# A decoder layer in which the rows are transposed and gated inside the latent attention loop, the shared expert's up products are unsplit fp32, and the experts' results are added by DMA to a copy of the rows

### What is the reference?

```python
x = _layernorm(x + local_attention(x))      # (64, 64, 256), 16 heads of 128, window mask
x = _layernorm(x + latent_attention(x, ctx))  # 16 heads, latent width 64
x = _layernorm(x + mixture(x))

# mixture: E = 16 experts, K = 2, width D = 256, inner I = 176, CAP = 128 rows an expert, 4096 tokens
logits = xt @ gate_w.T
scores = jnp.sqrt(jax.nn.softplus(logits))
_, idx = jax.lax.top_k(scores + gate_b, K)
w = jnp.take_along_axis(scores, idx, axis=1); w = w / jnp.sum(w, axis=1, keepdims=True)
onehot = jax.nn.one_hot(idx.reshape(-1), E, dtype=jnp.int32)
pos = jnp.sum(onehot * (jnp.cumsum(onehot, axis=0) - 1), axis=1)
valid = pos < CAP
out = jnp.einsum('eci,edi->ecd', silu(buf @ W1) * (buf @ W3), W2)   # buf: the valid rows by expert
y = (out[e, posc] * (w.reshape(-1) * valid)[:, None]).reshape(T, K, D).sum(axis=1)
shared = (silu(xt @ Ws1.T) * (xt @ Ws3.T)) @ Ws2.T
return y + shared
```

### What was edited?

In the local attention, a product of 512 columns (both parts of the weights) becomes two of 256 into the same half of a bank, and one addition of two goes; both remaining additions stand ahead of `mixed_lo(s, 0)`. ScalarE does `mixed_hi(s, 1)` sooner.

```diff
                     k = (HS * half + 2 * hp + e) * KC + c
                     start = half == 0 and j % (2 * KC) == 0 and hp == 0
                     stop = half == STEPS - 1 and j % (2 * KC) == 2 * KC - 1 and hp == HP - 1
-                    pe.matmul(ps_out[:, p, :, :], mix_hi[:, j % RING, hp, :], wvo[:, k, :, :],
-                              start=start, stop=False)
+                    pe.matmul(ps_out[:, p, 0, :], mix_hi[:, j % RING, hp, :], wvo[:, k, 0, :], start=start, stop=False)
+                    pe.matmul(ps_out[:, p, 0, :], mix_hi[:, j % RING, hp, :], wvo[:, k, 1, :], start=False, stop=False)
                     last = pe.matmul(ps_out[:, p, 0, :], mix_lo[:, j % RING, hp, :], wvo[:, k, 0, :],
                                      start=False, stop=stop)
                 last.then_inc(proj_done, 1)
...
             def residual(unit, p, first):
 
-                n = PAIRS * unit + p + 1
                 if p == 0:
                     dve.wait_ge(xr_in, 16 * (unit + 1))
                     dve.wait_ge(proj_done, STEPS * JOBS * (unit + 1))
                     if not first:
                         dve.wait_ge(stored, 16 * unit)
-                dve.tensor_tensor(y[:, p, :], ps_out[:, p, 0, :], x_res[:, p, :], ALU.add).then_inc(left_added, 1)
-                dve.wait_ge(left_added, n)
-                dve.tensor_tensor(y[:, p, :], ps_out[:, p, 1, :], y[:, p, :], ALU.add).then_inc(right_added, 1)
+                dve.tensor_tensor(y[:, p, :], ps_out[:, p, 0, :], x_res[:, p, :], ALU.add).then_inc(x_added, 1)
...
                 probs_lo(s, 0)
-                mixed_lo(s, 0)
                 if behind:
                     residual(unit - 1, 0, first=isinstance(unit, int) and unit == 1)
+                    residual(unit - 1, 1, first=False)
+                mixed_lo(s, 0)
                 mixed_lo(s, 1)
                 probs_lo(s, 1)
                 for j in range(2, JOBS):
                     mixed_lo(s, j)
-                    if behind and j == 2:
-                        residual(unit - 1, 1, first=False)
                     if behind and j in (3, 4):
```

```diff
+            def turn_rows(u):
+
+                pe.wait_ge(y_done, PAIRS * (u + 1))
+                for c in range(KC):
+                    for p in range(PAIRS):
+                        k = (c * PAIRS + p) * P
+                        last = pe.transpose(ps_front[:, 0, k:k + P], yn[:, p, c * P:(c + 1) * P], ident[:, :])
+                last.then_inc(yT_filled, 1)
+
+            def gate_products(u):
+
+                pe.wait_ge(yT_lo_done, u + 1)
+                if isinstance(u, int) and u:
+                    pe.wait_ge(logits_copied, u)
+                for p in range(PAIRS):
+                    some = slice(p * P, (p + 1) * P)
+                    dst = ps_front[:, 1, p * 2 * EXPERTS:(p + 1) * 2 * EXPERTS].rearrange("p (w e) -> p w e", w=2)
+                    for c in range(KC):
+                        pe.matmul(dst, turned[:, 0, c, some], gate[:, c, :, :], start=(c == 0), stop=False)
+                        last = pe.matmul(dst[:, 0, :], turned[:, 1, c, some], gate[:, c, 0, :],
+                                         start=False, stop=(c == KC - 1))
+                last.then_inc(logits_filled, 1)
+
...
+            def project(s, unit, half, gated=False):
 
                 for j in range(2):
+                    if gated and j == 1:
+                        pe.wait_ge(logits_copied, unit - LAG + 1)
                     if half == 0 and j == 0:
...
             def first_half(u, first=False):
 
                 s = u * STEPS
+                behind = not (isinstance(u, int) and u < LAG)
                 scores(s)
+                if behind:
+                    turn_rows(u - LAG)
                 turn(s - 1, 1)
                 output(s - 2, u - 1, 0, first)
-                project(s + 1, u, 1)
+                if behind:
+                    gate_products(u - LAG)
+                project(s + 1, u, 1, behind)
                 mix(s - 1, u - 1, 1)
...
+            def rows_hi(u):
+                act.wait_ge(yT_filled, u + 1)
+                nc.scalar.activation(turned[:, 0, :, :], ps_front[:, 0, :], ACT.Copy)
+                nc.scalar.activation(yT[:, :, bass.ds(u * UNIT, UNIT)], ps_front[:, 0, :], ACT.Copy).then_inc(yT_hi_done, 1)
+
+            def copy_logits(u):
+                act.wait_ge(logits_filled, u + 1)
+                act.sem_inc(logits_seen, 1)
+                nc.scalar.activation(logits[:, bass.ds(u * PAIRS, PAIRS), :, :], ps_front[:, 1, 0:4 * EXPERTS],
+                                     ACT.Copy).then_inc(logits_copied, 1)
...
+            def rows_lo(u):
+                dve.wait_ge(yT_hi_done, u + 1)
+                dve.tensor_tensor(turned[:, 1, :, :], ps_front[:, 0, :].rearrange("p (c t) -> p c t", c=KC),
+                                  turned[:, 0, :, :].bitcast(F32), ALU.subtract).then_inc(yT_lo_done, 1)
 
...
             def normalise(unit):
                 for p in range(PAIRS):
                     dve.wait_ge(rstd_done, PAIRS * unit + p + 1)
-                    dve.scalar_tensor_tensor(y_all[:, PAIRS * unit + p, :], y[:, p, :], mean_var[:, p, 0:1],
+                    if p == 0 and not (isinstance(unit, int) and unit == 0):
+                        dve.wait_ge(stored, 32 * unit)
+                        dve.wait_ge(yT_filled, unit)
+                    dve.scalar_tensor_tensor(yn[:, p, :], y[:, p, :], mean_var[:, p, 0:1],
                                              rstd[:, p, 0:1].to_broadcast([P, DIM]), ALU.subtract, ALU.mult) \
                         .then_inc(y_done, 1)
 
...
             def store(u):
                 sp.wait_ge(y_done, PAIRS * (u + 1))
-                sp.dma_start(out_pairs[:, bass.ds(u * PAIRS, PAIRS), :], y_all[:, bass.ds(u * PAIRS, PAIRS), :]) \
-                    .then_inc(stored, 16)
+                for rows in (out_pairs, out_too_pairs):
+                    sp.dma_start(rows[:, bass.ds(u * PAIRS, PAIRS), :], yn).then_inc(stored, 16)
 
             for n in range(2):
```

```diff
-            def turn_group(g):
-
-                if g >= 2:
-                    pe.wait_ge(xT_lo_done, g - 1)
-                for c in range(KC):
-                    for t in range(GROUP):
-                        last = pe.transpose(banks[:, 2 * (g % 2) + c, t * P:(t + 1) * P],
-                                            y_all[:, GROUP * g + t, c * P:(c + 1) * P], ident[:, :])
-                last.then_inc(x_filled, 1)
-
-            def logits(g):
-                pe.wait_ge(xT_lo_done, g + 1)
-                for n in range(GROUP * g, GROUP * (g + 1)):
-                    some = slice(n * P, (n + 1) * P)
+            def up(g):
+
+                for j in range(3):
+                    if g >= 2:
+                        pe.wait_ge(h_done, 2 * (g - 1))
                     for c in range(KC):
-                        pe.matmul(ps_logit[:, n, :, :], xT[:, 0, c, some], gate[:, c, :, :], start=(c == 0), stop=False)
-                        last = pe.matmul(ps_logit[:, n, 0, :], xT[:, 1, c, some], gate[:, c, 0, :],
-                                         start=False, stop=(c == KC - 1))
-                last.then_inc(logits_filled, 1)
-
-            def up(g):
-
-                some = slice(BLOCK * g, BLOCK * (g + 1))
-                for j in range(3):
-                    if g:
-
-                        if j == 0:
-                            pe.wait_ge(g_acted, 2 * g - 1)
-                        else:
-                            pe.wait_ge(h_done, 2 * g - 2 + j)
-                    n = 0
-                    for c in range(KC):
-                        for part, v in ((0, 0), (1, 0), (0, 1)):
-                            last = pe.matmul(banks[:, j, :], w_up[:, part, c, j, :], xT[:, v, c, some],
-                                             start=(n == 0), stop=(n == 3 * KC - 1))
-                            n += 1
+                        last = pe.matmul(up_bank(g, j), w_full[:, c, j, :], xT[:, c, BLOCK * g:BLOCK * (g + 1)],
+                                         start=(c == 0), stop=(c == KC - 1))
                     last.then_inc(up_filled, 1)
 
             def down(g):
 
-                pe.wait_ge(h_done, 2 * g + 2)
                 for i in range(2):
-                    if g:
-                        pe.wait_ge(shared_added, 2 * g - 1 + i)
+                    if g >= ROUND:
+                        pe.wait_ge(all_added, 2 * (g - ROUND) + i + 1)
                     for k in range(2):
-                        t = 2 * i + k
+                        some = slice(BLOCK * g + (2 * i + k) * P, BLOCK * g + (2 * i + k + 1) * P)
                         for c in range(2):
-                            last = pe.matmul(banks[:, 3 + i, k * DIM:(k + 1) * DIM], h_sh[g % 2][:, c, t * P:(t + 1) * P],
+                            last = pe.matmul(down_bank(g, i)[:, k * DIM:(k + 1) * DIM], h_sh[:, c, some],
```

(168 more changed lines are left out.)

372 lines of the change are left out of this document (158 added, 214 removed).

### Where does the old version spend its time?

The page is one execution under the profiler, slowest core; times in us unless marked ns, Lnnn a source line. Parts: engine busy times, 40 slices in busy tenths (PEclk is TensorE's granted clock), DMA queues, the critical chain, the costliest instruction groups (busy, mean ns, idle before and its releaser), DMA issues. The chain is left out here.

```text
span 1618.8 us, 36054 instructions
## 1 busy us (share of the span) xinstructions
PE 1484.4 (92%) x13972; PEld 1371.1 (85%) x13972; DVE 957.5 (59%) x1747; ACT 790.8 (49%) x1352; POOL 372.3 (23%) x418
## 2 busy tenths in 40 slices
PE   7999999999999999999999998789999999799850
PEld 6999999999999998998999997579999998788630
DVE  4555555555555545555555555169999998345318
ACT  4564464464464465465465464155555555231214
POOL 1110110110110110110110110044554553106447
PEclk9999999999999999999999998699999999579985
DMA  6101101101101101101101001622222221200467
GB/s 218 43 1 33 32 0 32 32 0 32 32 0 32 32 0 32 32 0 32 32 0 32 26 0 40 181 83 72 71 71 71 71 71 41 73 1 1 137 196 244
DMA packets 96621, 86.47 MB, mean 53 GB/s; under 512 B 17296, under 2 KB 94528, under 8 KB 96576
## 3 DMA queue, kind: packets, MB, share of 16 engines
q1 hardware_dynamic: 95040, 81.65, 17.3%
q0 software_dynamic: 1536, 4.20, 0.8%
HBM read 62.76 MB, written 23.07 MB: 53 GB/s over the span
## 5 line engine op out<-in xcount | busy, mean ns | idle before, releaser
L373 PE MATMUL a_ps_out<-a_wvo,a_mix_hi 128*128 128x512 f32 x1024 | 370.6, 397 | 0.8
L615 DVE TENSOR_TENSOR a_mix_lo<-a_ps_mix,a_mix_hi 128x512 fp32r<-128x512 f32 x256 | 175.4, 690 | 227.7 <-ACT a_mix_hi L494 226.7
L419 PE MATMUL a_ps_qk<-a_xT_hi,a_wqk_hi 128*128 128x256 f32 x1024 | 297.7, 291 | 2.4 <-POOL a_xT_lo L289 2.3
L419 PE MATMUL a_ps_qk<-a_xT_hi,a_wqk_lo 128*128 128x256 f32 x1024 | 289.4, 283 | 0.0
L419 PE MATMUL a_ps_qk<-a_xT_lo,a_wqk_hi 128*128 128x256 f32 x1024 | 289.0, 282 | 0.0
L375 PE MATMUL a_ps_out<-a_wvo,a_mix_lo 128*128 128x256 f32 x1024 | 288.4, 282 | 0.0
L466 ACT ACTIVATE carried<-a_ps_qk 128x512 f32<-128x512 f32 x256 | 152.8, 597 | 256.4 <-PE a_ps_qk L419 253.7
L494 ACT ACTIVATE a_mix_hi<-a_ps_mix 128x512 fp32r<-128x512 f32 x256 | 152.4, 595 | 188.7 <-PE a_ps_mix L359 188.7
L373 PEld LDWEIGHTS a_ps_out<-a_wvo,a_mix_hi 128*128 128x128 f32 x1024 | 193.2, 189 | 40.8 <-DVE a_y_and_res L627 3.6
L297 POOL TENSOR_TENSOR a_x_hl<-carried,a_x_hl 64x1024 fp32r<-64x1024 f32 x32 | 77.2, 2411 | 539.9 <-ACT a_x_hl L508 539.8
L419 PEld LDWEIGHTS a_ps_qk<-a_xT_hi,a_wqk_hi 128*128 128x128 f32 x1024 | 195.5, 191 | 4.9 <-issue 2.6
(11 more groups left out here) (259 smaller groups left out, 3075.7 us busy)
## 6 DMA issues: line engine op xcount, KB each, us to landing
carried<-x SPq DMA_DIRECT2D x32, 256.0 KB, 4.0
results<-l_zeros SPq DMA_DIRECT2D x16, 512.0 KB, 3.7
m_xT<-results SPq DMA_DIRECT2D x16, 512.0 KB, 8.8
a_xT_raw<-xT SPq DMA_DIRECT2D x16, 256.0 KB, 3.8
a_y_and_res<-x SPq DMA_DIRECT2D x16, 256.0 KB, 2.7
x<-a_y_and_res SPq DMA_DIRECT2D x16, 256.0 KB, 2.2
l_x_nat<-x SPq DMA_DIRECT2D x16, 256.0 KB, 3.0
l_x_res<-x SPq DMA_DIRECT2D x16, 256.0 KB, 2.8
```

Source lines behind the costliest of these rows:

```text
L373: pe.matmul(ps_out[:, p, :, :], mix_hi[:, j % RING, hp, :], wvo[:, k, :, :], start=start, stop=False)
L419: last = pe.matmul(dst, w, v[:, c, :], start=(n == 0), stop=(n == 3 * KC - 1))
L615: dve.tensor_tensor(lo, src, hi, ALU.subtract).then_inc(mix_lo_done, 1)
```

### What were the times without the change?

| what | value |
|---|---|
| the profiled execution's own time / its span | 1620.51 / 1618.8 us |
| 60 to 1020 us (local attention) | TensorE busy 937.98 of 960 us, granted clock 0.99 |
| 1400 to 1420 us (rows turned, gate products) | TensorE busy 20.00 of 20 us, granted clock 0.50 |
| 1540 to 1560 us (experts) | TensorE busy 15.41 of 20 us, granted clock 1.00 |
| 1580 to 1600 us (end) | TensorE 0, VectorE 19.58, GpSimd 18.81 of 20 us |

### What was expected?

TensorE was taken to bound the latent loop, and TensorE at half clock, then the routing chain, the mixture's front. Terms of -54 + 23 + 14 - 5 = -22 us led to 1600 us, range 1574 to 1626.

### What happened to the run time?

Faster: a run takes 1.7% less time than it did.

The changed kernel takes 1593.12 us (median of four executions, 1590.36 to 1599.35), the kernel before 1621.4 us beside it. The ratio is 0.9831, with a 95% interval from 0.9801 to 0.9861: about 27 us, or 1.7%, faster. The profiled executions have spans of 1618.8 and 1588.6 us, a difference of 30.2 us, and four marks that both traces have split it into five stretches. The attention's mark is the start of the first of the last two residual additions.

A forecast was written before the change was run, and what follows sets the result against it.

The forecast's parts named there:

- The front: Mixture's start to the plan's copy: turning, gate products and shared products leave the path, up products fit beside routing; -54 us.
- The latent loop: Latent loop: four transposes and eight small gate products added a unit, 1.3 us each, sixteen units and the tail; +23 us.
- The attention: Attention loop: a product of 512 columns becomes two of 256, at no cost; 0 us.
- The experts: Experts' sends: each waits for the one before, 4.3 us an expert instead of 3.4; +14 us.
- The end: Kernel's end: VectorE drops adding choice two, its 128x4 operation waits less, down products come beside it; -5 us.
- The rival: Experts and end: accumulating sends over 6 us, TensorE at half clock, down products 7 us a group; 1640 us, slower 0.15.

### Why was the prediction right, and which of its terms were not?

**The outcome, and its main cause.** The forecast was 1600 us, and faster; 1593.12 us came, against 1621.4 us before. Changes of whole times below are by the ratio to the kernel before, taken beside each. The kernel is faster because the stretch from the mixture's start to the routing plan fell from 116.4 to 73.2 us. Before, TensorE turned all rows and made all gate products there, 41.9 us long (1388.4 to 1430.3 us), at a granted clock that was 0.50 from 1400 to 1420 us, and the routing waited for the last of them; from there to the plan it took another 74.5 us, with split up products and down products beside it. After, the whole stretch takes 73.2 us. So the 41.9 us went, and the lighter load beside the routing gave next to nothing, for the reason under the front below. The change puts that work into the latent loop, where TensorE is at full clock: eight gate products cost 0.81 us there, against 1.7 us. With the gate products put back to the mixture's start, in an unsplit form of the same length, the latent block shrank by 13.1 us, the front (from the mixture's start to the plan) grew by 25.5 us, and the kernel took 1607.19 us, some 11 us more. The turning of the rows, about a third of the 41.9 us, was not put back by itself.

**The front (forecast -54 us, measured -43.2).** The argument was that the fp32 up products, 42 us at full clock, fit beside a routing chain of 60 to 65 us. The price of the products was right: in a run with another order 36 instructions, two to a product, took 15.72 us without a gap, so 0.87 us for a product of 512 columns, as forecast. True fp32 makes four passes through the array, says the Trainium skill ("FP8 and Floating Point Precision", TensorE Precision Notes). The trace agrees: 0.87 us are 3.8 times the 0.23 us from the start of a 512-column fp32r product to the start of the product behind it in the attention before. "Fit beside" failed. TensorE makes the up products of a group once VectorE has gated the group two before; VectorE stood behind one-hots that wait for TensorE's plan products; so each waited for the other, with TensorE idle 4.11, 3.62 and 1.68 us, and a granted clock of 0.75 from 1420 to 1440 us. With the same instructions in that other order, all up products ahead of the plan products and all gating ahead of most one-hots, the stretch took 60.5 us, inside the 60 to 65 of the forecast, and the kernel 1585.76 us, some 11 us less.

**The latent loop (forecast +23 us, measured +13.6).** The cost of one unit was right: 0.81 us for gate products (0.85 forecast) and 0.45 us for turning. It was multiplied by sixteen, and two things were left out. Three units are turned in the drain, where TensorE has waits anyway (before, 3.46 us ahead of one set of transposes), so they may cost less there; that is argued and not shown. And the block's borders moved: its first products came 12.1 us after the attention in place of 13.9, and from the end of the last normalisation to the mixture's first piece it takes 5.1 us in place of 3.0. What these rows give together (13 units of 1.26 us, +2.1, -1.8) is 16.7 us. The 3.1 us to the measured figure lie within what the block varies by: in five more executions with this block unchanged it took 385.0 to 388.7 us, so +14.0 to +17.7 us. In all of them the term stays below the 23 us.

**The attention (forecast 0, measured -15.4).** This step failed. The forecast looked at the product of 512 columns becoming two of 256, found no price, and passed over the order of ScalarE, which the diff also changed. TensorE had waited 14.2 us in 30 steps for the low part of the mixed rows, and that low part waits for ScalarE's high part; with ScalarE's instructions for the first two jobs (`mixed_hi`) each one copy for the next step sooner, 1.2 us are left. With that order alone put back, the wait was 16.0 us and the kernel took 1607.31 us, some 12 us more. With the wide product and its second addition put back and the order kept, the wait stayed at 1.2 us and the attention ended at 1004.5 us, inside the 1002.0 to 1006.0 us of five executions without that edit. The wait was to be seen in the profile of before, 16.3 us in the costliest groups, released by `a_mix_lo`.

**The experts (forecast +14 us, measured +27.1).** The mechanism was right, the size was not: a pace of 4.3 us a send was forecast against 3.4, and it was 4.81 against 3.27. The forecast took the transfer's 2.42 us from a plain write. An adding one takes 3.8 us from the start of its issue to its landing, 1.59 us of it GpSimd's issue; a plain one in the same chain took 2.7 and 0.99 us. And 13 of the 16 sends waited for a landing; the gathers that GpSimd issues behind the sends were held up with them, and TensorE waited 19.8 us for gathered rows, 1.8 us before. The rest of the stretch is that the first send starts 15.1 us behind the plan's copy (12.7 before) and that the last one lands 1.5 us later: 23.1 + 2.4 + 1.5 us make the 27. With plain writes in the same chain, which leave the addition out, the kernel took 1576.45 us; with adding sends to four copies, so that they overlap, but with three of the copies left out of the output, 1572.39 us: undoing either half of the cause takes back 19 or 20 us, without what a correct kernel would have to add for it. The wait can't simply be dropped: an accumulating DMA reads its destination and writes it later, and another write in between is lost, says the Trainium skill ("DMA: Bandwidth & Descriptors", Rules for kernel authors). No run here had two additions to the same rows under way, so none shows that loss.

**The end (forecast -5 us, measured -12.2).** VectorE's operation on 128x4 values fell from 1261 to 166 ns in the mean, over eight groups, as GpSimd's big addition beside it went; a group took VectorE 4.7 us before and 3.3 after, and the eight together 8.3 us less. The forecast named that operation, but took it for a small part. That GpSimd's addition was what held it is read from the trace before: the operation ended when the addition did (1585.06 and 1585.04 us), and took 0.17 us in the last group, with no addition beside it. No run changed this alone. The other 4.0 us lie between the last landing and VectorE's first addition.

**The rival.** The slower outcome needed sends of over 6 us and a TensorE at half clock behind them. The sends took 4.81 us. The clock did fall among the experts, to 0.73 from 1460 to 1480 us and 0.83 from 1500 to 1520 us. But the down products, which were to set the end at 7 us a group, did not: half were done while the last sends landed, and the other four groups took 16.07 us, 4.0 us a group, ahead of VectorE.

The five misses happened to offset each other: the front and the experts came out 24 us worse than forecast, the attention, the loop and the end 32 us better. That the total came closer than its parts is luck.

### What carries over to other kernels?

Look at what a stage starts with: here small products that everything waited for stood there, with VectorE busy only 4.77 of 20 us and TensorE at its lower clock, and the same products inside a dense loop cost half (0.81 us in place of 1.7 for eight). When engines hand work to each other in both directions, put what the slower one needs ahead of what only feeds back, and look for the wait in the profile before pricing the instructions: two moved instructions of ScalarE gave 12 us, one order of TensorE and VectorE 11 us. A chain of adding DMAs to one buffer costs issue, transfer and landing for each link, 4.81 us here; four buffers in turn let them overlap, at 3.49 us each. What summing the buffers at the end would cost was not measured.

### What did the runs show of the hardware that was not expected?

- In the run with the gate products at the mixture's start, TensorE ran 128 products of 16 columns back to back (27.47 of 28.00 us busy), and the granted clock stayed at 0.50, the 1.2 GHz level. TensorE had stood idle for 4.08 us shortly before. Over the 12 us behind them, in products of 512 columns, it was 0.88.
- An indirect DMA that adds 128 rows of 1 KB takes GpSimd 1.59 us to issue and lands 3.8 us after the start of the issue, the plain write 0.99 and 2.7 us. With up to four adding ones under way the median to landing was 4.5 us.
- In the attention, one product of 512 columns and two of 256 with the same weights took TensorE the same: 0.23 us to the start of the next product, and 0.12 us twice.
- VectorE's operation on 128x4 values took up to 1.63 us beside GpSimd's addition of 128x1024 and ended with it; without one beside it, 0.17 us.
